# A graph attention as one pass over gathered rows, with running maxima and rescaled sums

## The edit

The second attention becomes one phase, attend. POOL gathers rows of k and v as before. For each group VectorE makes the logits, and ScalarE copies the v halves aside into a ring of nine groups, with a column of ones behind them. Sums lag seven groups behind. For every 16 steps a chunk of logits is turned by TensorE, and VectorE's scans give the running maximum of every segment; the maximum at a chunk's end is carried to the next. ScalarE takes exponents of logit minus maximum and makes one-hots that already carry the weight, relu(w - w * |loc - lane|). TensorE multiplies these by the values. VectorE adds a step's 128 x 257 result to the tile's rows after scaling what stands there by a factor (shrink), which is below one where a segment goes on from an earlier chunk and its maximum has risen. There is one accumulator. The own rows go to memory (tab_own) in node_rows and come back among the loads of the bulk phase. deg comes from a ninth column in the first attention's sum. The tables of one-hots for the logits, and their wait order, stay as before with two buffers instead of four.

The diff; the new function is set further to the left, and "..." marks what is left out:

```diff
+def attend(nc, g, table, q, acc, scale):
+    CS, LAG = W, 7
+    V, NG, NCH = LAG + 2, STEPS // Q, STEPS // CS
+    C = D + 1
+    with Phase(nc) as ph:
+sb, ps, sem = ph.sb, ph.ps, ph.sem
+rows = sb("pair_rows", [P, W, 2 * D], F32)
+vals = sb("vals", [P, V, Q, C], F32)
+...
+ps_q = ps("ps_q", [P, 2, 2, 512])
+ps_s = ps("ps_s", [P, 3, 512])
+ps_c = ps("ps_c", [P, 512])
+...
+def product(n, j):
+    return ps_q[:, n % 2, j // 2, (j % 2) * D:(j % 2 + 1) * D]
+def turn_of(i):
+    c, r = i // Q - 1, i % Q
+    return (c, r) if 0 <= c < NCH else (c, -1)
+with nc.Block() as block:
+    @block.gpsimd
+    def _(pool):
+        for n in range(NG):
+            b = n % Q
+            if n >= Q:
+                pool.wait_ge(read, n - Q + 1)
+                pool.wait_ge(copied, n - Q + 1)
+            for j in range(Q):
+                nc.gpsimd.indirect_dma_start(
+                    out=rows[:, b * Q + j, :], out_offset=None, in_=table,
+                    in_offset=bass.IndirectOffsetOnAxis(ap=g.src_a[:, n * Q + j:n * Q + j + 1], axis=0)
+                ).then_inc(got[b], 16)
+    @block.sync
+    def _(sp):
+        sp.dma_start(cut[:], g.cut_slots[0:SLOTS].rearrange("(c r l) -> r c l", r=CS, l=P)).then_inc(cut_in, 16)
+        for n in range(NG):
+            b = n % Q
+            if n >= Q:
+                sp.wait_ge(sel_set, n - Q + 1)
+            sp.dma_start(locs[:, b, :], g.loc_slots[n * GP:(n + 1) * GP].partition_broadcast(P)).then_inc(locs_in[b], 16)
+    @block.scalar
+    def _(act):
+        a = nc.scalar
+        def copy(n):
+            b = n % Q
+            act.wait_ge(got[b], 64 * (n // Q) + 64)
+            if n >= V:
+                act.wait_ge(summed, (n - V) * Q + Q)
+            a.activation(vals[:, n % V, :, 0:D], rows[:, b * Q:(b + 1) * Q, D:2 * D], ACT.Copy).then_inc(copied, 1)
+        def exponents(c):
+            at = slice(c * CS, (c + 1) * CS)
+            act.wait_ge(lowered, c + 1)
+            a.activation(ex[:, 0, at], lower[:, c % 2, :], ACT.Exp)
+            a.activation(ex[:, 1, at], ps_c[:, 192:192 + CS], ACT.Exp).then_inc(raised, 1)
+            act.wait_ge(raised, c + 1)
+            a.activation(less[:, at], ex[:, 0, at], ACT.Copy, scale=-1.0).then_inc(flipped, 1)
+        def measure(m):
+            if m >= 2:
+                act.wait_ge(weighed, m - 1)
+            for j in range(Q):
+                ins = a.activation(far[:, m % 2, j, :], g.lane[:], ACT.Abs, scale=-1.0,
+                                   bias=g.loc_a[:, m * Q + j:m * Q + j + 1])
+            ins.then_inc(far_set, 1)
+        def weigh(m):
+            act.wait_ge(far_set, m + 1)
+            act.wait_ge(flipped, m // Q + 1)
+            if m >= 2:
+                act.wait_ge(summed, (m - 1) * Q)
+            for j in range(Q):
+                s = m * Q + j
+                ins = a.activation(sel[:, m % 2, j, :], far[:, m % 2, j, :], ACT.Relu,
+                                   scale=less[:, s:s + 1], bias=ex[:, 0, s:s + 1])
+            ins.then_inc(weighed, 1)
+        for i in range(NG + LAG):
+            if i < NG:
+                copy(i)
+            m = i - LAG
+            if -1 <= m < NG - 1:
+                measure(m + 1)
+            if 0 <= m < NG:
+                weigh(m)
+            c, r = turn_of(i)
+            if r == 2:
+                exponents(c)
+    @block.vector
+    def _(dve):
+        v = nc.vector
+        def select(n):
+            b = n % Q
+            dve.wait_ge(locs_in[b], (n // Q) * 16 + 16)
+            v.tensor_scalar(sel_t[:, n % 2, :, :].rearrange("p j e -> p (j e)"), locs[:, b, :],
+                            g.pidx[:], None, ALU.is_equal).then_inc(sel_set, 1)
+        def score(n, j):
+            b, s = n % Q, n * Q + j
+            if j == 0:
+                dve.wait_ge(got[b], 64 * (n // Q) + 64)
+                dve.wait_ge(read, n)
+            ins = v.tensor_tensor_reduce(prod[:, j, :], rows[:, b * Q + j, 0:D], product(n, j),
+                                         scale, 0.0, ALU.mult, ALU.add, lg[:, s:s + 1])
+            if j == Q - 1:
+                ins.then_inc(read, 1)
+        def add(k, tile):
+            dve.wait_ge(shrunk, 2 * (k // CS) + 2)
+            dve.wait_ge(added, k)
+            dve.wait_ge(summed, k + 1)
+            to = acc[:, ds(tile, 1), 0:C].rearrange("p a c -> p (a c)")
+            v.scalar_tensor_tensor(to, to, shrink[:, k:k + 1], ps_s[:, k % 3, 0:C], ALU.mult, ALU.add).then_inc(added, 1)
+        def peak(c):
+            dve.wait_ge(turned, 4 * c + 1)
+            v.tensor_tensor_scan(tops[:, c % 2, :], cut[:, c, :], ps_c[0:CS, 0:P], -BIG, ALU.add, ALU.max).then_inc(chained, 1)
+        def carry(c):
+            at = c * CS
+            dve.wait_ge(turned, 4 * c + 2)
+            dve.wait_ge(chained, 3 * c + 1)
+            v.tensor_tensor_scan(ends[:, at + 1:at + CS + 1], passing[:, at:at + CS], ps_c[0:1, P:P + CS],
+                                 ends[:, at:at + 1], ALU.add, ALU.max).then_inc(chained, 1)
+        def settle(c):
+            o = Order(dve, own, 4 * c)
+            top = tops[:, c % 2, :]
+            dve.wait_ge(turned, 4 * c + 3)
+            o.link(v.tensor_copy(start[:, c % 2:c % 2 + 1], ps_c[0:CS, 160:161]))
+            o.link(v.tensor_tensor_scan(top, cut[:, c, :], ps_c[0:CS, 0:P], start[:, c % 2:c % 2 + 1], ALU.add, ALU.max))
+            o.link(v.tensor_tensor_scan(top[:, P - 2::-1], cut[:, c, P - 1:0:-1], top[:, P - 2::-1], top[:, P - 1:P],
+                                        ALU.add, ALU.max))
+            o.then(v.scalar_tensor_tensor(drop[:, c % 2:c % 2 + 1], cut[:, c, 0:1], start[:, c % 2:c % 2 + 1], top[:, 0:1],
+                                          ALU.add, ALU.subtract))
+            dve.wait_ge(own, 4 * c + 4)
+            dve.sem_inc(chained, 1)
+        def lower_to(c):
+            dve.wait_ge(turned, 4 * c + 4)
+            if c >= 2:
+                dve.wait_ge(raised, c - 1)
+            v.tensor_tensor(lower[:, c % 2, :], lg[:, c * CS:(c + 1) * CS], ps_c[:, 176:176 + CS], ALU.subtract).then_inc(lowered, 1)
+        def rescale(c):
+            at = slice(c * CS, (c + 1) * CS)
+            dve.wait_ge(raised, c + 1)
+            v.scalar_tensor_tensor(shrink[:, at], ex[:, 1, at], -1.0, first[:, at], ALU.add, ALU.mult).then_inc(shrunk, 1)
+            dve.wait_ge(shrunk, 2 * c + 1)
+            v.tensor_scalar(shrink[:, at], shrink[:, at], 1.0, None, ALU.add).then_inc(shrunk, 1)
+        v.memset(ones[:], 1.0).then_inc(cleared, 1)
+        v.memset(ends[:, 0:1], -BIG).then_inc(cleared, 1)
+        v.memset(vals[:, :, :, D:C], 1.0).then_inc(cleared, 1)
+        v.memset(acc[:, :, 0:C], 0.0).then_inc(cleared, 1)
+        dve.wait_ge(cut_in, 16)
+        v.tensor_reduce(whole[:], cut[:], AX_X, ALU.min).then_inc(through, 1)
+        select(0)
+        select(1)
+        dve.wait_ge(spread, 1)
+        v.tensor_copy(passing[:], ps_s[0:1, 0, 0:STEPS]).then_inc(kept, 1)
+        v.tensor_scalar(first[:], ps_s[:, 1, 0:STEPS], g.pidx[:], None, ALU.is_equal).then_inc(placed, 1)
+        dve.wait_ge(cleared, 4)
+        dve.wait_ge(kept, 1)
+        dve.wait_ge(placed, 1)
+        ...
+        for i in range(NG + LAG + 1):
+            if i < NG:
+                dve.wait_ge(made, i + 1)
+                if i + 2 < NG:
+                    select(i + 2)
+            m = i - LAG
+            if 0 <= m < NG:
+                tiles = [tiles[1], loaded(nc, mybir.EngineType.DVE, g.tile_row, m * Q, Q, NT - 1)]
+            c, r = turn_of(i)
+            for j in range(Q):
+                if i < NG:
+                    score(i, j)
+                k = m * Q + j - 2
+                if 0 <= k < STEPS:
+                    add(k, (tiles[1] if j >= 2 else tiles[0])[(j - 2) % Q])
+                if r == 0 and j == 2:
+                    peak(c)
+                elif r == 1 and j == 0:
+                    carry(c)
+                elif r == 1 and j == 3:
+                    settle(c)
+                elif r == 2 and j == 1:
+                    lower_to(c)
+                elif r == 3 and j == 1:
+                    rescale(c)
+    @block.tensor
+    def _(pe):
+        t = nc.tensor
+        def score(n, j, tile):
+            if j == 0:
+                pe.wait_ge(sel_set, n + 1)
+                if n >= 2:
+                    pe.wait_ge(read, n - 1)
+            ins = t.matmul(product(n, j), sel_t[:, n % 2, j, :], q[:, ds(tile, 1), :].rearrange("p a c -> p (a c)"),
+                           start=True, stop=True)
+            if j == Q - 1:
+                ins.then_inc(made, 1)
+        def total(m, j):
+            k = m * Q + j
+            if j == 0:
+                pe.wait_ge(weighed, m + 1)
+                pe.wait_ge(copied, m + 1)
+            if k >= 3:
+                pe.wait_ge(added, k - 2)
+            t.matmul(ps_s[:, k % 3, 0:C], sel[:, m % 2, j, :], vals[:, m % V, j, :], start=True, stop=True).then_inc(summed, 1)
+        def turn_logits(c):
```

(78 more changed lines are left out.)

40 lines of the change are left out of this document (33 added, 7 removed).

## The program it belongs to

```python
q, k, v = x @ Wq + bq, x @ Wk + bk, x @ Wv + bv
logits = sum(q[dst] * k[src], axis=-1) / sqrt(d)
m = segment_max(logits, dst); e = exp(logits - m[dst])
attn = e / segment_sum(e, dst)[dst]
h = relu(segment_sum(attn[:, None] * v[src], dst) + x @ Ws + bs)
deg = maximum(segment_sum(ones, dst), 1)
```

## The kernel as it stood

| | |
|---|---|
| median of three runs | 6060.62 us |
| the profiled execution | 6067.83 us |
| its span, first to last instruction | 6066.0 us |
| TensorE, VectorE, ScalarE, GpSimd busy | 76%, 51%, 26%, 54% of the span |
| mean granted TensorE clock | 0.82 of full speed |
| DMA engines moved | 195 GB/s on average |

### Profiler output for the unedited kernel

One profiled execution on the slowest core, in us unless ns is written; L12 is line 12 of the kernel. 1 busy time (PEld: TensorE's weight loads), 2 busy tenths in 40 slices (PEclk: granted clock), 3 DMA queues, 4 the chain that ended last, 5 costly groups with the idle time before them and its releaser, 6 DMA issues. The chain is left out here.

```text
span 6066.0 us, 86088 instructions
## 1 busy us (share of the span) xinstructions
PE 4589.0 (76%) x23427; PEld 3587.9 (59%) x23428; DVE 3108.4 (51%) x8140; ACT 1578.2 (26%) x4023; POOL 3267.1 (54%) x2940
## 2 busy tenths in 40 slices
PE   3888486899875555879995969837466788788878
PEld 3777365677644334557775956525455677677745
DVE  5655577423344435743234139868824455455564
ACT  1000185333200005801001424437332122122221
POOL 1777687677757775700003037767313777577710
PEclk8555598999987777989996985569787899899988
DMA  4999565000169994645864646669453788688810
GB/s 116 331 339 321 168 226 171 9 1 1 20 204 337 335 329 155 217 144 184 264 196 157 211 139 203 213 246 327 140 182 108 246 262 267 192 263 261 256 41 27
DMA packets 726482, 1183.82 MB, mean 195 GB/s; under 512 B 100953, under 2 KB 503754, under 8 KB 726054
## 3 DMA queue, kind: packets, MB, share of 16 engines
q1 hardware_dynamic: 341830, 554.07, 29.3%
q0 software_dynamic: 135904, 356.79, 19.4%
q10 hardware_dynamic: 248448, 269.39, 12.4%
HBM read 818.35 MB, written 361.10 MB: 194 GB/s over the span
## 5 line engine op out<-in xcount | busy, mean ns | idle before, releaser
L2454 POOL DMA_INDIRECT max_rows<-tab,src_r x784 | 743.6, 948 | 315.4 <-issue 230.0
L403 POOL DMA_INDIRECT counts<-put_n,put_at x400 | 563.1, 1408 | 202.7 <-issue 134.9
L2496 PE MATMUL ps_t<-ident,max_rows 128*128 128x128 f32 x3136 | 430.3, 295 | 148.1 <-DMA max_rows<-tab,src_r 147.7
L2551 DVE TENSOR_TENSOR_SCAN run<-same,run,ps_t 128x256 f32<-128x256 bf16 x392 | 271.4, 734 | 471.5 <-PE ps_t L2496 471.5
L2496 PEld LDWEIGHTS ps_t<-ident,max_rows 128*128 128x128 f32 x3136 | 400.4, 207 | 173.5 <-DMA max_rows<-tab,src_r 173.1
L1939 POOL DMA_INDIRECT slot_rows<-xn,into x100 | 102.2, 1022 | 739.4 <-DVE into L1931 710.2
L1011 POOL DMA_INDIRECT late_rows<-tab,src_a x416 | 420.1, 1010 | 145.4 <-issue 117.8
L707 POOL DMA_INDIRECT logit_rows<-tab_kv,src_a x416 | 399.0, 959 | 175.7 <-issue 118.8
L707 POOL DMA_INDIRECT logit_rows<-tab,src_a x416 | 423.0, 1017 | 126.7 <-issue 114.2
L826 PE MATMUL ps_a<-msg,sel 128*128 128x264 f32 (+1 forms) x1664 | 413.6, 397 | 89.1 <-DVEq L758 46.4
L988 PE MATMUL ps_b<-q,sel_t 128*128 x832 | 301.8, 530 | 222.6 <-DVE sel_t L906 222.5
(11 more groups left out here) (482 smaller groups left out, 9979.5 us busy)
## 6 DMA issues: line engine op xcount, KB each, us to landing
blocks<-counts SPq DMA_DIRECT2D x390, 320.0 KB
slot_rows<-logit_rows ACTq DMA_DIRECT2D x208, 512.0 KB
edge_rows<-slot_rows SPq DMA_DIRECT2D x208, 512.0 KB
seg_rows<-back ACTq DMA_DIRECT2D x196, 512.0 KB, 5.2
slot_rows<-late_rows SPq DMA_DIRECT2D x104, 512.0 KB
sum_rows<-slot_rows SPq DMA_DIRECT2D x104, 512.0 KB
counts<-zeros ACTq DMA_DIRECT2D x130, 320.0 KB
wf<-in_L_ffn_W SPq DMA_DIRECT2D x57, 512.0 KB
```

The costliest lines, as they stand in the source:

```text
L403: nc.gpsimd.indirect_dma_start(out=g.counts, out_offset=bass.IndirectOffsetOnAxis(ap=g.put_at[:, j:j + 1], axis=0), in_=g.put_n[:, j:j + 1 ...
L2454: nc.gpsimd.indirect_dma_start(out=rows[:, b * Q + j, :], out_offset=None, in_=table, in_offset=bass.IndirectOffsetOnAxis(ap=g.src_r[:, n ...
L2496: ins = t.matmul(ps_t[:, n % R, h, at:at + P], rows[:, b * Q + 2 * h + j, c * P:(c + 1) * P], g.ident[:], start=False, stop=c == KD - 1 an ...
L2551: v.tensor_tensor_scan(run[:, b, c, 0:HG], same[:, b, 0:HG], ps_t[:, n % R, 0, c * HG:(c + 1) * HG], run[:, (b - 1) % Q, c, GP - 1:GP], AL ...
```

## A guess before measuring

POOL's gather issuing was taken to pace the new pass. Terms: -829.6 + 558 + 2 + 9.8 + 1.5 = -258 us, from 6067.8 profiled to 5810, or 5802 us on the median basis; range 5778 to 5909.

## On the chip

New time over old: 0.9579, so faster.

The changed kernel takes 5802.65 us (median of four runs, 5795.13 to 5817.08). The kernel before took 6061.65 us beside it. The ratio is 0.9579, with a 95% interval of 0.9557 to 0.9600: faster. The forecast was 5802 us, from 5778 to 5909. The profiled execution took 5817.08 us, the slowest of the four, with a span of 5815.3 us. The forecast for that basis was 5810.

What follows compares the result with a forecast made beforehand.

Steps and rivals of the forecast that it cites:

- The pace of the pass: In the attention pass, POOL's 416 gathers, 1.25 us apart, set the pace: 521.5 us, plus 4 for irregular gaps.
- that 4 us: Inside the pass, a gather waits for a read some 4 us earlier in the four-group ring; waits taken at nothing.
- A: VectorE bounds the pass, 5.1 to 5.7 us a group: +10 to +72 us, 5812 to 5874; chance 0.18 with E.
- E: Lag or ring makes POOL stop every four groups by 1 to 2 us: +26 to +52; chance within A's 0.18.
- The sizes: Work per group of four steps at full clock: POOL 5.01 us, VectorE 4.25, TensorE 4.25, ScalarE 3.8.
- The end of the pass: After the last gather: 4.5 us landing, 3.7 to one-hots, 18.6 for seven turns, 0.6 exponents, 2.5 last sums.
- The start: Before the first products about 19 us, plus 3 at half clock; the 20 us ring leaves POOL standing 2.5 us.
- The own rows: Stored in the phase before, +2 us; loaded back among the weights, +9.8 us, or +6 if partly beside other loads' latency.
- The ninth column: The first attention's ninth column and the degree copy: +1.5 us, between 0 and 4.
- B: VectorE stretches POOL's gathers in the pass: up to +50 us, 5852; chance 0.08.
- C: TensorE's clock is half part of the time, 6.04 us a group on average: +107 us, 5909; chance 0.13.
- D: TensorE stays at half clock throughout the pass: +286 us, result 6088, slower than before; chance 0.06.

Runs made afterwards that it cites:

- the short gathers: Every gather of the changed kernel brings 256 of a row's 512 numbers, the values left out and filled with zero once: 5809.21 us, ratio 0.9593.
- The added operations: One more VectorE operation in every group of the changed kernel's new pass, in two runs: 5809.98 us with one input, 5811.46 us with two SBUF inputs.

## Afterwards

### Why the prediction was right, point by point

**The pace of the pass** was the main term, and it held: 416 gathers, 1.25 us apart, 527.7 us from first start to last end against 528 forecast (521.5 + 4 + 2.5). The 521.5 is 416 times 1.254 us, the median distance between two starts in the trace of before; with the 1.25 us that the prediction shows it would be 520. That instructions pace them and not bytes was only argued from the 99% of DMA time in the earlier trace rows; the short gathers show it.

**"I take the waits inside the pass at nothing; their cover is that 4 us"** gave the right number with a wrong cover. The four groups in the ring do cover a late read, but a ring only absorbs delays, it doesn't raise the rate of a loop. One wait, ScalarE's exponents for the lowered logits, came round once a chunk; with half the gathers it held a group at 4.84 us. That is 0.2 us short of POOL's pace, where the prediction had seen 0.8 us of room above VectorE's 4.25. Rivals A and E were closer than the text says: the one-hots on VectorE brought A about. One of the signs of being right failed: VectorE's idle time was not mostly a wait for the rows (4.3 us), but for TensorE's products and sums (63.2 us); it is ScalarE that waits for the rows (70.0 us).

**The sizes.** The 480 us of the steady part are 94.7 groups of 5.07 us. So VectorE was busy 383.44 / 94.7 = 4.05 us a group (4.25 forecast), TensorE 4.21 (4.25), ScalarE 3.88 (3.8). ScalarE's copy took 1.05 us (1.1 assumed), its distances 1.26 (1.28), but the weighted one-hots 1.63 instead of 1.28: with a scale and a bias from each partition an activation of 128 columns takes 479 ns, with a bias alone 386 (the functions differ too, Relu and Abs; which of the two makes the difference was not tried). Beside the gathers this is hidden. In the last seven turns it isn't: they took 2.9 us each instead of 2.65.

**The end of the pass** was the term that was mis-sized. From the last gather's end to the last addition's end are 37.4 us where 4.5 + 3.7 + 18.6 + 0.6 + 2.5 = 29.9 had been summed. Some 1.8 us are the longer one-hots, 4.1 us are one wait of ScalarE for the lowered logits of the last chunk:

```profile
2296.60 0.21 ACT L1082 ACTIVATE ex<-lower 128x16 f32<-128x16 f32 x1 [4.12 <-DVE lower L1173]
```

The rest seems to be the additions at the very end, 0.68 us apart, of which 0.20 us is the hand-over between two additions. The whole pass took 565.1 us instead of 558. Part of the 37.4 us is chance: in the five other kernels with all gathers, one-hots on ScalarE and nothing more on VectorE, the same stretch took 33.2 to 34.8 us, still 3 to 5 us more than forecast.

**The start** cost about what was forecast, 2.5 us, but by luck. VectorE's first product begins 16.6 us after the first gather, where 19 and 3 had been summed, so the full ring never stopped POOL:

```profile
1763.27 0.41 DVE L1133 CUSTOM_DVE_ANT_0 prod<-pair_rows,ps_q 128x256 f32<-128x256 f32 x1
```

What stopped it was the one gather of 4.24 us, 3.3 us longer than the others.

**The own rows.** The load cost +7.7 us (49.9 us from the first load's issue to the next phase, 42.2 before), forecast +9.8 with +6 as the other end. From the last addition to the first load are 1.6 us, 0.75 before, which no term had. The store with the end of its phase cost +1.6 (forecast +2).

**The ninth column** was put at +1.5 us. The profiled execution has the first attention's gathers over 554.1 us, against 548.5 before. It is hardly the column: the ten experiments have it too and show 540.8 to 549.0 us. That part of the program varies by some 13 us from execution to execution, which may also be why this profile is the slowest of its four runs.

Added up on the profiled basis: -829.6 + 565.1 + 1.6 + 7.7 + 0.9 = -254.3, and some 4 us more elsewhere, most of it chance in the first attention, -250.7 in all against -258 forecast. The sum thus missed by 7 us on the basis on which it was made. The median agrees with 5802 to a microsecond, because the profile that I started from lay 7 us above its median, and this one 14 us above its own. So close an agreement is luck; that the time lies near the middle of the range is not.

**The rivals.** B, gathers stretched by VectorE, had 0 to +50 us. They took 965 ns against 959 before, 401.3 us against 399.0, and the one long gather alone accounts for 3.3 us. C and D, the clock: 0.95 in the steady part. The profile decides these for this load; that half clock would cost what the text says was not tried. What the prediction held against D was misread: the stretch at half clock had not only products of 16 to 100 columns, but also 208 of 512 columns, which took 127 of its 272 busy us.

### What to carry to other kernels

Where one engine paces a phase, ask also how far the second limit lies behind it, and look for it in the waits that come round once in a block and not in busy shares: take away half of the pacing work for one run, and the next limit shows itself. Put the step that waits for another engine behind all work that doesn't need it. Large loads that only a later step needs get their own semaphore. And cost the real form of an instruction, with its number of operands from each partition: at 128 columns that was a quarter on ScalarE and a factor of two on VectorE.

### What the runs showed of the hardware that was not expected

- An indirect gather on POOL that starts beside a VectorE reduction of 16 x 3328 bf16 numbers (3.55 us, one input, SBUF to SBUF) takes 3.9 to 5.0 us instead of 0.95 in the ten profiles with that reduction, and ends 1.6 us after it. A clearing of 5.41 us and products and additions with one input in PSUM don't do this. In the steady part 31 of 381 gathers took more than 1.0 us, and all 31 ran beside the one-hot operation on VectorE, which also reads bf16 from SBUF and writes SBUF; 78 others ran beside it and took the usual time. The Trainium skill, SBUF — State Buffer, "SBUF: two separate sides", names two forms of VectorE that take the shared port pair for a whole instruction, a two-port performance mode and two SBUF inputs. It counts the one-hot's operation, `tensor_scalar`, among those that can enter such a mode, and says that `tensor_reduce` never contends on this chip. The prediction weighed the two SBUF inputs alone. The slower gathers beside the one-hots fit the first form, though no row names the mode. The 4.24 us beside a `tensor_reduce`, and the 1.79 us when it is split, do not agree with the last, and the measurement decides; why a reduction holds the gather stays open. The added operations stretched the gathers by 19 ns on average with one input and by 8 ns with two.
- Half the bytes in a gather change neither its 0.95 us nor the 0.30 us to the next.
- TensorE's granted clock did not fall where TensorE did more: 0.95 at 338.62 busy us in 410, 0.98 at 364.81, and 1.00 in the run with half the gathers and late exponents, at 96%.
- An operation of VectorE on 128 columns with two numbers from each partition takes 361 ns where 180 had been expected from wider ones.
